# Value products of an attention kernel regrouped: both query blocks at once over the inner keys, and the 64-row rests of two heads in one zero-padded operand

### What does this kernel compute?

```python
def _L0_ffn_ref(x, gate_w, w1, w2, w3):         # 8 experts of 64, the 2 best of each row
    scores = jax.nn.softmax(xf @ gate_w, axis=-1)
    top_scores, top_idx = jax.lax.top_k(scores, TOP_K)
    ...
    h = silu(einsum('etd,edh->eth', xs, w1)) * einsum('etd,edh->eth', xs, w3)
    return einsum('eth,ehd->etd', h, w2).sum(axis=0)

def _L0_attn_ref(x, in_proj_w, in_proj_b, out_w, out_b):   # 2048 rows, 16 heads of 8
    q, k, v = ...                                # x @ in_proj_w.T + in_proj_b, by heads
    scores = einsum('bhqd,bhkd->bhqk', q, k) * scale
    scores = where(abs(row - key) > 64, -inf, scores)      # a window of 64 rows each way
    attn = softmax(scores)
    return einsum('bhqk,bhkd->bhqd', attn, v) @ out_w.T + out_b

x = x + 0.5 * _L0_ffn_ref(layernorm(x), ...)
x = x + _L0_attn_ref(layernorm(x), ...)
x = x + 0.5 * _L0_ffn_ref(layernorm(x), ...)
```

### What does the change do?

The value products of a quad were 16 matmuls of 64 query columns: 8 over a full chunk of 128 keys (one for each head and block) and 8 over the remaining 64 keys. Now the two 64-key rests of a pair of heads are one matmul over 128 rows, whose weights (`vm`) hold the two heads' values in separate rows and columns, 41 wide, with zeros elsewhere: 4 matmuls in each quad. For the inner queries the 128 keys of a head's full chunk are the inner tile for both query blocks, so that one matmul of 128 columns serves both: 4 in a quad. The outer queries keep 8 matmuls over full chunks. To match, the keys lie in memory so that each head of a pair reads its own order of blocks (`k_in`, with a fourth block copied by VectorE), the mask follows, GpSimd and VectorE fill zeros and ones, the value projection is regrouped, and ScalarE writes the values in five operations instead of three and the keys in three instead of four.

```diff
--- before.py
+++ after.py
@@ -34,14 +34,15 @@
 LOWER, UPPER = slice(0, EH // 2), slice(EH // 2, EH)
 NCH = EH // P
 VD = HD + 1
+FOLD = 32 + VD
 BLOCK = 64
 KEYS = BLOCK + 2 * HALO_WIDTH
 
-EVEN, ODD, MIDDLE = 0, (2, 6), (4, 8)
-CHUNKS = 10
+SHARED, EVEN, ODD, CHUNKS = 0, 2, 4, 6
+
 
 ROWS = 32
 GROUP = ROWS // HD
@@ -88,7 +89,7 @@
     m.bq, m.bk, m.bv = (m.w[:, 2 * EH + i:2 * EH + i + 1] for i in range(3))
     m.mine = m.w[:, 2 * EH + 3:]
     m.bo = sb("bo", [P, C])
-    m.bands = sb("bands", [P, OWN_TILES, KEYS], BF16)
+    m.bands = sb("bands", [P, 4 * BLOCK + KEYS], BF16)
     m.mhalf = sb("mhalf", [P, OWN_TILES])
     m.centring = sb("centring", [C, C])
     m.gatec = sb("gatec", [C, E])
@@ -267,14 +268,20 @@
     j.q = sb("q", [C, P])
     j.qm = sb("qm", [C, OWN_TILES, GROUP, P])
 
-    j.k = sb("k", [C, OWN_TILES, 2, 3, BLOCK])
+    j.k_in = sb("k_in", [C, 2, 4, BLOCK])
+    j.k = sb("k", [C, 2, 3, BLOCK])
+
     j.v = sb("v", [P, CHUNKS, H // 2, VD])
+
+    j.vm = sb("vm", [P, 2 * OWN_TILES, H // 2, FOLD])
 
     j.s_q_ps = sem("q_ps")
     j.s_k_ps = sem("k_ps")
     j.s_q = sem("q")
     j.s_qm = [sem(f"qm{t}") for t in range(OWN_TILES)]
     j.s_k = sem("k")
+    j.s_k_turned = sem("k_turned")
+    j.s_padding = sem("padding")
     j.s_k_shared = sem("k_shared")
     j.s_ones = sem("ones")
     j.s_v_ps = sem("v_ps")
@@ -434,6 +441,9 @@
     pool.wait_ge(m.ident_set, 1)
     nc.gpsimd.tensor_scalar(m.centring[:], m.ident, -1.0 / C, None, ALU.add).then_inc(m.centring_set, 1)
     nc.gpsimd.memset(j.v[:], 1.0).then_inc(j.s_ones, 1)
+    pool.wait_ge(j.s_ones, 1)
+    nc.gpsimd.memset(j.vm[BLOCK:, :, :, 0:32], 0.0).then_inc(j.s_ones, 1)
+    pool.wait_ge(j.s_ones, 2)
 
     pool.wait_ge(m.mhalf_set, 1)
     pool.wait_ge(n1.s_ve, OWN_TILES)
@@ -449,8 +459,9 @@
     scaled_twice(f1, HALO)
     rstd(n2, OUTER)
 
-    pool.wait_ge(j.s_k, 3)
-    nc.gpsimd.tensor_copy(j.k[:, OUTER, :, 0:2, :], j.k[:, INNER, :, 0:2, :]).then_inc(j.s_k_shared, 1)
+    pool.wait_ge(j.s_k, 2)
+    nc.gpsimd.tensor_copy(j.k[:, 0, 0:2, :], j.k_in[:, 0, 0:2, :]).then_inc(j.s_k_shared, 1)
+    nc.gpsimd.tensor_copy(j.k[:, 1, 0:2, :], j.k_in[:, 1, 0:3:2, :]).then_inc(j.s_k_shared, 1)
 
     pool.wait_ge(j.s_q, 1)
     nc.gpsimd.tensor_tensor(j.qm[:, OUTER], j.q[:].unsqueeze(1).broadcast_to([C, GROUP, P]),
@@ -613,6 +624,9 @@
         variance(n2, t)
 
     nc.vector.memset(m.small[:, 2 * E:], 0.0).then_inc(m.pad_set, 1)
+    nc.vector.memset(j.vm[0:BLOCK, :, :, HD:VD], 1.0).then_inc(j.s_padding, 1)
+    nc.vector.memset(j.vm[BLOCK:, :, :, 32 + HD:FOLD], 1.0).then_inc(j.s_padding, 1)
+    nc.vector.memset(j.vm[0:BLOCK, :, :, VD:FOLD], 0.0).then_inc(j.s_padding, 1)
     dve.wait_ge(m.in_x, 16)
     stats(n1, m.x0, INNER)
     stats(n1, m.x0, OUTER)
@@ -674,8 +688,9 @@
         for i in range(QUAD):
             head = QUAD * quad + i
             pair, at = head // 2, slice(i % 2 * KEYS, (i % 2 + 1) * KEYS)
+            first = ((1 - i % 2) * BLOCK, 4 * BLOCK)[head // H]
             nc.vector.tensor_tensor_reduce(
-                out=a.sc[:, pair, at], in0=a.score[i][:, 0:KEYS], in1=m.bands[:, head // H, :],
+                out=a.sc[:, pair, at], in0=a.score[i][:, 0:KEYS], in1=m.bands[:, first:first + KEYS],
                 scale=-HD ** -0.5, scalar=CEILING, op0=ALU.add, op1=ALU.min,
                 accum_out=a.mx[:, head:head + 1]).then_inc(a.s_max, 1)
 
@@ -756,6 +771,8 @@
                                        1.0, f.ww[:, t, half], ALU.add, ALU.mult).then_inc(f.s_h[t], 1)
 
     hidden_from(f1, HALO)
+    dve.wait_ge(j.s_k, 2)
+    nc.vector.tensor_copy(j.k_in[:, :, 3, :], j.k_in[:, ::-1, 0, :]).then_inc(j.s_k_turned, 1)
     dve.wait_ge(m.in_bands, 16)
     for quad in range(QUADS):
         extremes(quad)
@@ -834,10 +851,12 @@
             nc.scalar.activation(f.hT[:, t, 2 * i:2 * i + 2, :].rearrange("p n q -> p (n q)"), f.hT_ps[t][i], ACT.Copy
                                  ).then_inc(f.s_hT, 1)
 
-    def keys(tile, t, at, blocks):
+    def keys(tile, out, ps):
         act.wait_ge(j.s_k_ps, tile + 1)
-        nc.scalar.activation(j.k[:, t, :, at, :], j.k_ps[tile].rearrange("c (b k) -> c b k", b=2)[:, blocks],
-                             ACT.Identity, bias=m.bk).then_inc(j.s_k, 1)
+        nc.scalar.activation(out, ps, ACT.Identity, bias=m.bk).then_inc(j.s_k, 1)
+
+    def blocks(tile):
+        return j.k_ps[tile].rearrange("c (b k) -> c b k", b=2)
 
     transposed(n1, f1.xnT[:, INNER, :], INNER)
     transposed(n1, f1.xnT[:, OUTER, :], OUTER)
@@ -852,24 +871,41 @@
     tanh(f1, HALO)
     transposed(n2, j.xnT[:, INNER, :], INNER)
     act.wait_ge(m.in_wa, 16)
-    keys(INNER, INNER, 0, slice(None))
-    keys(INNER, INNER, 2, slice(None, None, -1))
+    keys(INNER, j.k_in[:, :, 1:3, :].rearrange("c s n k -> c s (n k)"),
+         j.k_ps[INNER].unsqueeze(1).broadcast_to([C, 2, P]))
     weights_centred(m.gatec[:], m.gatec_ps, 1)
     weights_centred(m.w1c[:], m.w1c_ps, 2)
     transposed(n2, j.xnT[:, OUTER, :], OUTER)
-    keys(OUTER, INNER, 1, slice(None))
+    keys(OUTER, j.k_in[:, :, 0, :], blocks(OUTER))
     weights_centred(m.w3c[:], m.w3c_ps, 3)
     act.wait_ge(j.s_q_ps, OUTER + 1)
     nc.scalar.activation(j.q[:], j.q_ps[OUTER], ACT.Identity, bias=m.bq).then_inc(j.s_q, 1)
 
-    def values(chunks, rows, n, first):
-        act.wait_ge(j.s_ones, 1)
+    def values(chunks, n, first):
+        act.wait_ge(j.s_ones, 2)
         act.wait_ge(j.s_v_ps, n + 1)
         c = chunks.stop - chunks.start
-        ps = j.v_ps[n][rows, first * BLOCK:(first + c) * BLOCK]
-        nc.scalar.activation(j.v[rows, chunks, :, 0:HD], ps.rearrange("p (n h d) -> p n h d", n=c, h=H // 2), ACT.Copy
-                             ).then_inc(j.s_v, 1)
+        nc.scalar.activation(j.v[:, chunks, :, 0:HD],
+                             j.v_ps[n][:, first * BLOCK:(first + c) * BLOCK].rearrange("p (n h d) -> p n h d", n=c, h=H // 2),
+                             ACT.Copy).then_inc(j.s_v, 1)
+
+
+    def lower_values(n, t, first):
+        act.wait_ge(j.s_padding, 3)
+        act.wait_ge(j.s_v_ps, n + 1)
+        nc.scalar.activation(j.vm[0:BLOCK, 2 * t:2 * t + 2, :, 0:HD],
+                             j.v_ps[n][0:BLOCK, first * BLOCK:(first + 2) * BLOCK].rearrange("p (n h d) -> p n h d", n=2,
+                                                                                           h=H // 2),
+                             ACT.Copy).then_inc(j.s_v, 1)
+
+
+    def upper_values(first):
+        act.wait_ge(j.s_v_ps, 1)
+        nc.scalar.activation(j.vm[BLOCK:, :, :, 32:32 + HD].rearrange("p (t n) h d -> p t (n h) d", t=OWN_TILES),
+                             j.v_ps[0][BLOCK:, first * BLOCK:(first + 2) * BLOCK].rearrange("p (r d) -> p r d", d=HD)
+                             .unsqueeze(1).broadcast_to([BLOCK, OWN_TILES, H, HD]),
+                             ACT.Copy).then_inc(j.s_v, 1)
 
     def exponential(pair):
@@ -915,14 +951,16 @@
             heads_transposed(0)
         exponential(2 * quad)
         if quad == 0:
-            values(slice(EVEN, ODD[OUTER]), slice(0, P), 0, 0)
+            values(slice(SHARED, ODD), 0, 0)
+            lower_values(0, INNER, 4)
+            upper_values(4)
         else:
             pair_transposed(2 * quad - 1)
         if quad == 3:
-            keys(HALO, OUTER, 2, slice(None))
+            keys(HALO, j.k[:, :, 2, :], blocks(HALO))
         if quad == 4:
-            values(slice(ODD[OUTER], MIDDLE[OUTER]), slice(0, P), 1, 0)
-            values(slice(MIDDLE[OUTER], CHUNKS), slice(0, BLOCK), 1, 2)
+            values(slice(ODD, CHUNKS), 1, 0)
+            lower_values(1, OUTER, 2)
         exponential(2 * quad + 1)
         if quad == 2:
             transposed(n2, j.xnT[:, HALO, :], HALO)
@@ -1031,13 +1069,18 @@
                                     j.xnT[:, tile, half * BLOCK:(half + 1) * BLOCK], wv, start=True, stop=True)
         return last
 
+    def project_shared_values(place):
+        wv = m.wv.rearrange("c (h e d) -> c e h d", e=2, d=HD)[:, place]
+        nc.tensor.matmul(j.v_ps[0][:, place * BLOCK:(place + 1) * BLOCK], j.xnT[:, INNER, :], wv, start=True, stop=True)
+
     def project_own_values():
-        pe.wait_ge(j.s_k, 3)
+        pe.wait_ge(j.s_k, 2)
+        project_shared_values(0)
+        project_shared_values(1)
         for b in range(2):
-            project_values(0, EVEN + b, 0, (0, (INNER, b)), (1, (OUTER, b)))
-            project_values(0, ODD[INNER] + b, 1, (0, (OUTER, b)), (1, (INNER, 1 - b)))
-            project_values(0, MIDDLE[INNER] + b, 0, (0, (INNER, 1 - b)))
-            last = project_values(0, MIDDLE[INNER] + b, 1, (1, (INNER, b)))
+            project_values(0, 2 + b, 0, (0, (OUTER, b)), (1, (INNER, b)))
+            project_values(0, 4 + b, 0, (0, (OUTER, b)))
+            last = project_values(0, 4 + b, 1, (1, (OUTER, b)))
         last.then_inc(j.s_v_ps, 1)
 
     def project_halo_keys():
@@ -1046,7 +1089,7 @@
 
     def project_halo_values():
```

(65 more changed lines are left out.)

### Where does the old version spend its time?

One profiled execution on the slowest core, in us unless ns is written; L12 is line 12 of the kernel. 1 busy time (PEld: TensorE's weight loads), 2 busy tenths in 40 slices (PEclk: granted clock), 3 DMA queues, 4 the chain that ended last, 5 costly groups with the idle time before them and its releaser, 6 DMA issues.

```text
span 57.6 us, 1727 instructions; the slowest of 8 cores (56.6 to 57.6 us)
## 1 busy us (share of the span) xinstructions
PE 50.7 (88%) x639; PEld 33.5 (58%) x639; DVE 41.5 (72%) x182; ACT 31.0 (54%) x90; POOL 16.6 (29%) x33
## 2 busy tenths in 40 slices
PE   4999769998899969999899999899999997994940
PEld 1335324536668835886457676477667795952820
DVE  1073774899996591878997867997968867799920
ACT  0074050734154659796799693998973361745000
POOL 5805030876038406300630000000003206459000
DMA  0684982000000000000000000000000000000011
GB/s 0 151 89 100 284 275 88 2 0 0 6 0 0 0 0 0 11 6 0 0 11 0 0 0 11 0 0 0 11 0 0 11 0 6 0 0 0 0 46 46
DMA packets 1880, 1.66 MB, mean 29 GB/s; under 512 B 336, under 2 KB 1616, under 8 KB 1872
## 3 DMA queue, kind: packets, MB, share of 16 engines
q1 hardware_dynamic: 1152, 0.95, 7.3%
q10 hardware_dynamic: 720, 0.60, 3.6%
HBM read 1.42 MB, written 0.13 MB: 27 GB/s over the span
## 4 chain that ended last, share of the span: by engine, by line
PE 47%; DVE 23%; DMA 11%; issue 8%; POOL 3%; ACT 2%; SPq 1%; DVEq 0%; POOLq 0%
DMA w<-in_w 11%; PE psum L1079 9%; PE psum L1065 7%; PE psum L1103 4%; PE psum L1110 4%; PE psum L981 3%; PE psum L1201 3%; PE psum L975 3%; PE psum L1030 3%; PE psum L1127 3%; DVE f_g L575 2%; DVE f_hT L755 2%; DVE a_sc L677 2%; DVE f_u L742 2%; DVE f_h L582 2%
## 5 line engine op out<-in xcount | busy, mean ns | idle before, releaser
L879 ACT ACTIVATE a_pr<-a_sc,a_mx 128x192 f32<-128x192 f32 x32 | 12.7, 446 | 2.3 <-DVE a_mx L677 2.2
L677 DVE CUSTOM_DVE_ANT_0 a_sc<-psum,bands 128x192 f32<-128x192 f32 x32 | 9.5, 353 | 2.5 <-PE psum L1065 2.3
L408 POOL TENSOR_TENSOR n_rstd<-n_ve,mhalf 128x1 f32<-128x1 f32 x6 | 3.3, 544 | 23.8 <-DVE n_ve L502 23.7
L987 PE MATMUL psum<-const-bfloat16-1.0 128*128 128x512 bf16 x19 | 6.9, 500 | 0.8 <-PEq L1307 0.8
L1079 PE MATMUL psum<-ident,a_pr 128*128 128x128 f32 x48 | 7.2, 280 | 0.4 <-ACT a_pr L879 0.3
L1079 PEld LDWEIGHTS psum<-ident,a_pr 128*128 128x128 f32 x48 | 5.2, 141 | 2.0 <-ACT a_pr L879 1.5
L1065 PE MATMUL psum<-k,qm 32*64 32x192 f32 x128 | 5.3, 347 | 0.0
L684 DVE COPY a_pT<-psum 128x384 f32<-128x384 f32 x8 | 4.4, 552 | 0.7 <-PE psum L1079 0.7
L417 POOL TENSOR_TENSOR f_uu<-f_u,f_sc 128x512 f32<-128x512 f32 x3 | 3.8, 1272 | 2.6 <-DVE f_u L565 2.1
L884 ACT ACTIVATE a_pT<-psum 128x384 f32<-128x384 f32 x8 | 3.8, 481 | 0.7 <-PE psum L1079 0.7
L987 PEld LDWEIGHTS psum<-const-bfloat16-1.0 128*128 128x128 bf16 x19 | 2.3, 123 | 3.3 <-issue 2.8
(11 more groups left out here) (108 smaller groups left out, 99.7 us busy)
## 6 DMA issues: line engine op xcount, KB each, us to landing
w<-in_w ACTq DMA_DIRECT2D x1, 259.5 KB, 7.2
w<-in_w ACTq DMA_DIRECT2D x2, 128.0 KB, 4.1
w<-in_w SPq DMA_DIRECT2D x2, 128.0 KB, 6.7
w<-in_w SPq DMA_DIRECT2D x1, 256.0 KB, 7.5
x<-in_x SPq DMA_DIRECT2D x1, 128.0 KB, 2.5
out<-x SPq DMA_DIRECT2D x2, 64.0 KB, 1.5
bands<-in_bands SPq DMA_DIRECT2D x1, 96.0 KB, 7.4
x<-in_x SPq DMA_DIRECT2D x1, 64.0 KB, 2.4
```

The source lines that it names most:

```text
L677: nc.vector.tensor_tensor_reduce(out=a.sc[:, pair, at], in0=a.score[i][:, 0:KEYS], in1=m.bands[:, head // H, :], scale=-HD ** -0.5, scalar ...
L879: nc.scalar.activation(a.pr[:, pair, e * KEYS:(e + 1) * KEYS], a.sc[:, pair, e * KEYS:(e + 1) * KEYS], ACT.Exp, bias=a.mx[:, head:head + 1 ...
L987: nc.tensor.matmul(m.idle_ps[bank][:, 0:columns], nc.const_aps.tensor(1.0, [P, P], BF16), nc.const_aps.tensor(1.0, [P, columns], BF16), st ...
```

### How long did it take before?

| | |
|---|---|
| time, median of 3 runs | 58.98 us (58.92 to 59.12) |
| the profiled execution: its own time, and its span on the slowest core | 59.31 us, 57.6 us |
| granted TensorE clock | 1.00 on seven cores, 0.997 on one |
| busy over the span: PE, DVE, ACT, POOL | 88%, 72%, 54%, 29% |
| busy from 24 to 26 us: PE, DVE, ACT | 2.00, 1.36, 2.00 us of 2 |
| busy from 30 to 32 us: PE, DVE, ACT | 2.00, 1.61, 2.00 us of 2 |
| chain that ended last, by engine | PE 47%, DVE 23%, DMA 11%, issue 8%, POOL 3%, ACT 2% |
| its share in the value products, lines 1103 and 1110 | 4% and 4% |

### What was expected?

The prediction took TensorE to set the pace where the change acts, with ScalarE nearly as full. About 0.85 us saved less 0.4 us for ScalarE made 0.45 us off 58.98 us: 58.5 us, range 57.9 to 59.2.

### Did it help?

The kernel now needs 1.1% more time.

The changed kernel took 59.7 us (median of 5 runs, 59.44 to 62.07) against 58.98 us before. The ratio is 1.0113, with a 95% interval of 1.0064 to 1.0162: slower by 0.7 us, where 0.45 us faster had been forecast. Some executions of either kernel are longer, because a core gets its weights late or the cores of one die show a granted clock of about 0.95, and the ratios leave the longest ones out.

What follows compares the result with a forecast made beforehand.

Steps and rivals of the forecast that it cites:

- the wrong step: In the quads' value products on TensorE, fewer but wider passes were to save 0.7 to 1.0 us over all eight.
- The row used for the wide form: The value projection's 0.85 us for 24 passes, 35 ns each, taken to price 8 passes with 41-wide weights at 0.28 us.
- ScalarE's extra work: Writing the first values in three operations adds 0.5 us, partly absorbed by idle time; 0.3 to 0.5 us taken off the gain.
- the way that the prediction named as the strongest to the other side: ScalarE's extra 0.5 us delays every later exponential and 41-wide passes save nothing: 59.3 us; chance of slower 0.2.
- the sum: Whole kernel: about 0.85 us saved on TensorE less 0.4 us for ScalarE, so 0.45 us faster.
- The fills: VectorE and GpSimd fills near the start were to fit into waits of 2.23 and 1.99 us.

### Why was the prediction wrong?

**What made the kernel slower.** The kernel took 59.7 us instead of 58.98; 0.38 us of the loss lie outside the longest core's span and 0.2 us inside. The main cause is GpSimd's program: the change gives it two operations more, a zero fill and a second key copy. The time outside the longest core's span rose from 1.72 us (55 runs, 1.67 to 1.83) to 2.10 us. With one fill of a single column and its waits added to the unchanged kernel's GpSimd it was 1.98 us; with seven tiny instructions, two of them on GpSimd, 2.09 us; with three on VectorE alone 1.74 us; with two semaphores more 1.74 us; with a mask input 64 columns longer 1.75 us. And with the whole change kept, but these two operations moved to VectorE, it was 1.72 us. That last kernel has VectorE's and ScalarE's extra operations and still pays nothing outside, so the payer is GpSimd. The cost goes evenly with the number of records that GpSimd has in the trace of a core, operations and separate waits together: 53 in the kernel before and in the one with both operations moved, 55 with one fill and its waits (0.26 us more outside with a fill of one column, 0.24 with the change's own fills), 56 in the changed kernel and with the seven tiny instructions (0.38 and 0.37 us), about 0.12 us a record. No run adds a wait alone, so that the waits pay like the operations is an inference. The execution times alone don't resolve the effect: their intervals overlap (1.0019 to 1.0137 for the change again, 0.9992 to 1.0089 with the two operations moved), and with the seven tiny instructions the total was level with the kernel before. What carries the cause is the time outside the span, whose ranges are apart, while the median core's span stays at 56.95 to 57.05 us in the unchanged kernel with one or two GpSimd operations more. Whether the time goes by before the first instruction of the span or behind its last no run tells, nor why it is spent.

**Where the gain should have been: the wrong step.** The prediction priced the passes with 41-wide weights at 35 ns and those over 128 columns at 28 to 35 ns, against 21 ns for the old ones, which was to save 0.12 to 0.18 us in an inner quad and 0.06 in an outer one. They saved nothing: each new group of 8 passes takes 0.35 or 0.34 us, 44 and 43 ns a pass, and replaces 16 passes of 0.34 us. TensorE's groups by form from 22 to 50 us in the changed kernel, core 7, and in the kernel before, core 5, two cores whose first up projection begins at the same moment (the mean is the life of one pass in the pipeline, not its share of time):

```profile
...
L1151 PE MATMUL psum<-a_pT,vm 128*41 128x64 f32 x64 | 3.5, 227 | 0.0
...
L1163 PE MATMUL psum<-a_pT,v 128*9 128x64 f32 x64 | 1.6, 220 | 0.0
L1156 PE MATMUL psum<-a_pT,v 128*9 128x128 f32 x32 | 1.6, 275 | 0.0
...
```

```profile
...
L1103 PE MATMUL psum<-a_pT,v 128*9 128x64 f32 x128 | 3.3, 220 | 0.0
L1110 PE MATMUL psum<-a_pT,v 64*9 64x64 f32 x128 | 3.3, 217 | 0.0
...
```

The prices were averages over whole groups, and a group has two parts. The timelines of the same cores, asked from later and later moments, show them: each row starts at the next set of passes and counts those that are left. The kernel before, then the changed one:

```profile
...
27.97 0.35 PE L1103 MATMUL psum<-a_pT,v 128*9 128x64 f32 x12
28.03 0.29 PE L1103 MATMUL psum<-a_pT,v 128*9 128x64 f32 x8
...
```

```profile
...
28.17 0.34 PE L1151 MATMUL psum<-a_pT,vm 128*41 128x64 f32 x6
28.22 0.28 PE L1151 MATMUL psum<-a_pT,vm 128*41 128x64 f32 x4
...
28.43 0.41 PE L1156 MATMUL psum<-a_pT,v 128*9 128x128 f32 x8
28.55 0.29 PE L1156 MATMUL psum<-a_pT,v 128*9 128x128 f32 x4
...
```

Four passes of 9-wide weights over 64 columns start every 56 ns, 14 ns a pass; two of 41-wide weights every 56 ns, 28 ns a pass; four of 9-wide weights over 128 columns every 114 ns, 28.5 ns a pass. So each new pass costs exactly twice an old one, and halving their number gains nothing. What is left of each group, 0.11 to 0.13 us, falls at its two ends, where one form of matmul gives way to the next: a group of 16 old passes is 4 x 56 ns and 0.12 us, one of 8 with 41-wide weights 4 x 56 ns and 0.13 us, one of 8 over 128 columns 2 x 114 ns and 0.11 us. A quad has two groups before and after, so this part stays too. The Trainium skill, "TensorEngine Tiling (Array Packing)", section "Tiling Modes", splits the array over 128 rows into four tiles of 32 columns or two of 64; the trace agrees, with four passes or two in 56 ns. In units of a 32-wide strip over 64 columns, the pair of chunks was 16 before and 16 after: 4 matmuls of two strips and 64 columns for the rests make 8, 4 of one strip and 128 columns make 8. The count shows why a fold of two heads at column offsets 0 and 32 can't gain: it halves the matmuls and doubles their width.

The row used for the wide form, 24 passes of the value projection in 0.85 us, had 64-wide weights and 64 columns, and its passes start two at a time every 58 ns, 29 ns each. The average of 35 ns hides a change of form spread over 24 passes, the 21 ns of the old passes one spread over 16, and the new groups have 8. In the changed kernel this projection, regrouped, takes longer with fewer passes. TensorE's timeline, core 7 (start, duration, what):

```profile
...
21.94 0.58 PE L1114 MATMUL psum<-k_in,qm 32*64 32x192 f32 x16
22.45 0.66 PE L1074 MATMUL psum<-w,xnT 128*128 128x64 f32 x4
23.04 0.69 PE L1068 MATMUL psum<-w,xnT 128*64 128x64 f32 x16
23.66 0.87 PE L1114 MATMUL psum<-k_in,qm 32*64 32x192 f32 x16
24.46 1.16 PE L1019 MATMUL psum<-w,f_hT 128*128 128x128 f32 x8
...
```

From 22.45 us, 4 passes with 128-wide weights and 16 with 64-wide ones last until the scores begin at 23.66, 1.21 us, where the old 24 took 0.85 (22.33 to 23.18 us). The 128-wide passes start 0.11 us apart, as passes over 128 columns do (6 of them in 0.66 us of the chain at 37.62 us), so 4 of them take 0.21 us more than the 8 of 29 ns that they replace, and there is one change of form more. Here the count of strips and columns fails: it would give a 128-wide pass over 64 columns 56 ns. It costs nothing, since the scores behind it wait for VectorE and the down projection begins at 24.46 against 24.35 us, behind by the 0.11 us that were there already.

**ScalarE's extra work: mechanism right, size too large.** The prediction had three operations of 1.0 us in all instead of one of 468 ns, taken up by an idle of 0.52 us, with 0.3 to 0.5 us of delay left behind. ScalarE's timeline of the changed kernel, core 7, and of the kernel before, core 5 (start, duration):

```profile
...
23.13 0.81 ACT L915 ACTIVATE a_pr<-a_sc,a_mx 128x192 f32<-128x192 f32 x2 [0.64 <-DVE a_mx L692]
23.85 0.38 ACT L889 ACTIVATE v<-psum 128x256 f32<-128x256 f32 x1
24.12 0.27 ACT L897 ACTIVATE vm<-psum 64x128 f32<-64x128 f32 x1
24.41 0.40 ACT L905 ACTIVATE vm<-psum 64x256 f32<-64x256 f32 x1
24.84 1.50 ACT L915 ACTIVATE a_pr<-a_sc,a_mx 128x192 f32<-128x192 f32 x4
26.36 0.49 ACT L920 ACTIVATE a_pT<-psum 128x384 f32<-128x384 f32 x1
...
```

```profile
...
23.02 0.80 ACT L879 ACTIVATE a_pr<-a_sc,a_mx 128x192 f32<-128x192 f32 x2 [0.52 <-DVE a_mx L677]
23.73 0.47 ACT L871 ACTIVATE v<-psum 128x384 f32<-128x384 f32 x1
24.11 1.57 ACT L879 ACTIVATE a_pr<-a_sc,a_mx 128x192 f32<-128x192 f32 x4
26.20 0.49 ACT L884 ACTIVATE a_pT<-psum 128x384 f32<-128x384 f32 x1 [0.53 <-PE psum L1079]
...
```

The three take 0.38, 0.27 and 0.40 us, 1.05 in all, and the four exponentials behind them begin at 24.84 instead of 24.11 us. The idle of 0.53 us ahead of the transposed copy is gone: the copy begins at 26.36 against 26.20 us. Of these 0.16 us, 0.11 were there before the values, so ScalarE's additions cost 0.05 us, not 0.3 to 0.5. Of the way that the prediction named as the strongest to the other side, 59.3 us, one half came true, that the 41-wide passes cost as much as those they replace (0.35 against 0.34 us), and the other, a delay of every later exponential, did not happen.

**The start of the scores: not in the sum.** Before the first scores TensorE now also waits for the turned key copy. The last transposes ahead of them are over at 21.87 us against 21.89, yet the first score begins at 21.94 us against 21.82, where it still overlapped them, and VectorE reads it at 22.73 against 22.62. On all eight cores of the two profiled executions it begins 0.32 to 0.36 us behind the start of the last transpose, against 0.20 us, and from there to the last instruction all cores of both kernels take 35.3 to 35.5 us. The turned copy itself was done by 21.52 us, in idle time, as foreseen. That the additional wait breaks the overlap of the passes is the likely reading; no run isolates it. The changed kernel with its two added GpSimd operations moved to VectorE has the same late start (0.33 us). With ScalarE's 0.05 us these 0.12 make up nearly all of the 0.2 us inside the span.

**The fills.** They were said to fit into waits at the start, and they do: with the four fills alone added to the kernel before the first up projection began at 7.3 to 7.9 us, no later than before. The step missing from the sum is another: the prediction put an operation in idle time at nothing, and for GpSimd this was false by 0.38 us, outside the part that the profile shows. The second key copy was not in the prediction at all.

### What carries over to other kernels?

Cost small tiled matmuls by width times columns, the width rounded up to the strip that the weights occupy, and only then by their number: merging saves nothing when the product stays the same. Count the changes of form between groups beside that, and take a pass's price from the distance of its starts and not from a group's average. The product held here up to 64-wide weights, and not for 128-wide ones over 64 columns. Before calling an operation free because its engine idles, compare the execution time less the longest span as well; here that difference stays within 0.16 us over 55 runs of one kernel while the total scatters by over 1 us, so it resolves effects of 0.2 us that the ratio can't. Look then whether the spans shrink in exchange, as the total may not show it. A helper operation that can go to either engine is better put where it costs nothing outside the span, here VectorE.

### What did the runs show of the hardware?

- A one-column fill on GpSimd that ran 0.10 us in idle time added, with its waits, 0.26 us outside the span (1.98 against 1.72 us, 11 and 55 runs); with a second one, four instructions on VectorE and one on ScalarE it was 2.09 us (10 runs); three on VectorE alone added 0.02 (4 runs).
- Passes with 9-wide weights over 64 columns started four at a time every 56 ns, with 41-wide weights two at a time every 56 ns, with 9-wide weights over 128 columns four at a time every 114 ns. With 128-wide weights over 64 columns they started every 0.11 us, one at a time.
- Each group of one form had 0.11 to 0.15 us beyond its passes, in groups of 8, 16 and 24 passes.
- Contraction over 128 rows and over 64 rows cost the same in the kernel before, 0.34 us in the chain for 16 passes of 9-wide weights each: the half-empty matmuls paid for their strip and columns, not for their rows.
